# Target attention on eight cores: group 6 in fine loads, the last group in parts of six and seven steps, the last projection by rows

## The diff under test

Group 6 is loaded and transposed in seven loads, as group 7 was. Group 7 is split after 6 steps in place of 8. VectorE makes no copies for the first part any more, and six in place of four for the second. The order of transposes, maxima, weights and scores in groups 6 and 7 is written anew. The projection of groups 0 to 2 stays as it was (`outW` stationary, `ctxT` moving, the result transposed); those of groups 3 to 5 and of groups 6 and 7 have their operands exchanged (`ctxT` stationary, `outW` moving), give rows of the result, and go to banks, copies and stores of their own. The projection of groups 3 to 5 is spread between the last weighted sums and transposes. The host puts the two outputs together.

```diff
@@ -19,11 +19,12 @@
 GROUP = TILES * A * PAIR
 LOADS = [(0, 4), (4, 8), (8, 11), (11, 13)]
 FINE_LOADS = [(0, 2), (2, 4), (4, 6), (6, 8), (8, 10), (10, 12), (12, 13)]
+PROJECTED = 3
 NEG = -3.0e38
 FLOOR = -1.0e37
 
 
-def target_attention(nc, consts, hist, hist_end, mask, yT):
+def target_attention(nc, consts, hist, hist_end, mask, yT, y_rows):
     F32 = mybir.dt.float32
     BF16 = mybir.dt.bfloat16
     I32 = mybir.dt.int32
@@ -31,8 +32,8 @@
     ACT = mybir.ActivationFunctionType
     AX = mybir.AxisListType
 
-    D, B = yT.shape
-    L = mask.shape[1]
+    D = yT.shape[0]
+    B, L = mask.shape
     FULL = L // J
     T = FULL + 1
     END = L - FULL * J
@@ -52,13 +53,17 @@
 
 
     WHOLE = GROUPS - 1
-    UNITS = [(g, 0, T) for g in range(WHOLE)] + [(GROUPS - 1, 0, 8), (GROUPS - 1, 8, T)]
+    UNITS = [(g, 0, T) for g in range(WHOLE)] + [(GROUPS - 1, 0, 6), (GROUPS - 1, 6, T)]
     A1, B1 = WHOLE, WHOLE + 1
 
-    TURNED = [LOADS] * WHOLE + [FINE_LOADS]
+    FINE = GROUPS - 2
+    TURNED = [LOADS if g < FINE else FINE_LOADS for g in range(GROUPS)]
 
     def loads(g):
-        return FINE_LOADS if g == GROUPS - 1 else LOADS
+        return LOADS if g < FINE else FINE_LOADS
+
+    BY_ROWS = [(PROJECTED, 6), (6, GROUPS)]
+    TURNED_COLUMNS = PROJECTED * GROUP
 
     WARM_UPS = 4
     NU = len(UNITS)
@@ -80,13 +85,13 @@
     COPIES = [(tile, a) for tile in range(TILES) for a in range(A)]
 
     def act_copies(u):
-        return {A1: COPIES[0:4], B1: COPIES[0:6]}.get(u, COPIES[0:8])
+        return {B1: COPIES[0:5]}.get(u, COPIES[0:8])
 
     def dve_copies(u):
-        return {A1: COPIES[4:9], B1: COPIES[6:10]}.get(u, [])
+        return {B1: COPIES[5:11]}.get(u, [])
 
     def pool_copies(u):
-        return {A1: COPIES[9:16], B1: COPIES[10:16]}.get(u, COPIES[8:16])
+        return {B1: COPIES[11:16]}.get(u, COPIES[8:16])
 
     ctx = ExitStack()
     with ctx:
@@ -117,8 +122,9 @@
         factor = sb("factor", [P, NU])
         ctx_part = [sb(f"ctx_part{n}", [P, D]) for n in range(len(JOINED))]
         ctx_rows = [sb(f"ctx_rows{k}", [P, D]) for k in range(2)]
-        ctxT = sb("ctxT", [P, GROUPS, TILES * A, H, PAIR])
-        y_out = sb("y_out", [P, B])
+        ctxT = sb("ctxT", [P, H, GROUPS, TILES * A, PAIR])
+        y_out = sb("y_out", [P, TURNED_COLUMNS])
+        y_part = [sb(f"y_part{n}", [(g1 - g0) * GROUP, D]) for n, (g0, g1) in enumerate(BY_ROWS)]
         mask_in = sb("mask_in", [P, CHUNKS, L], I32)
 
         masked = [sb(f"masked{c}", [P, T, PAIR, J], BF16) for c in range(CHUNKS)]
@@ -143,7 +149,7 @@
         ps_product, ps_u = ps_ctx, [ps_y, ps_scores[1]]
 
         x_loaded = [[sem(f"x_loaded{k}_{i}") for i in range(len(LOADS))] for k in range(XBUFS)]
-        fine_loaded = [sem(f"fine_loaded{i}") for i in range(len(FINE_LOADS))]
+        fine_loaded = [[sem(f"fine_loaded{g}_{i}") for i in range(len(FINE_LOADS))] for g in range(FINE, GROUPS)]
         consts_loaded = sem("consts_loaded")
         mask_loaded = sem("mask_loaded")
         ident_zeroed = sem("ident_zeroed")
@@ -190,6 +196,8 @@
         ctxT_copied = sem("ctxT_copied")
         y_ready = sem("y_ready")
         y_copied = sem("y_copied")
+        part_ready = [sem(f"part_ready{n}") for n in range(len(BY_ROWS))]
+        part_copied = [sem(f"part_copied{n}") for n in range(len(BY_ROWS))]
         y_stored = sem("y_stored")
 
         def make_masked(engine, c):
@@ -202,6 +210,10 @@
                                             wrong_half[:, b2:b2 + 1], ALU.is_equal, ALU.max)
             return last
 
+        def part_bank(n):
+            g0, g1 = BY_ROWS[n]
+            return [ps_y, ps_ctx[(WHOLE - 2) % 4]][n][0:(g1 - g0) * GROUP, D * (1 - n) * 2:D * (1 - n) * 2 + D]
+
         def ctx_bank(u):
             return ps_ctx[u % 4][:, 0:D]
 
@@ -221,9 +233,6 @@
             else:
                 engine.wait_ge(ctx_by_act, g + 1)
 
-
-        PROJECTED = [(0, 3), (3, GROUPS)]
-        STORED_EARLY = PROJECTED[-1][0] * GROUP
 
         block = ctx.enter_context(nc.Block())
 
@@ -233,7 +242,7 @@
             def load(g, i):
                 k, (t0, t1) = g % XBUFS, loads(g)[i]
                 whole = min(t1, FULL)
-                loaded = fine_loaded[i] if g == GROUPS - 1 else x_loaded[k][i]
+                loaded = x_loaded[k][i] if g < FINE else fine_loaded[g - FINE][i]
                 if whole > t0:
                     rows = hist[g][t0 * STEP:whole * STEP].rearrange("(p f) -> p f", p=P)
                     sp.dma_start(x[k][:, t0:whole].rearrange("p t s d -> p (t s d)"), rows).then_inc(loaded, 16)
@@ -258,11 +267,13 @@
                     sp.wait_ge(ctx_ready, PARTS[g - XBUFS][-1] + 1)
                 for i in range(len(loads(g))):
                     load(g, i)
-            sp.wait_ge(y_copied, len(PROJECTED) - 1)
-            sp.dma_start(yT[:, 0:STORED_EARLY], y_out[:, 0:STORED_EARLY]).then_inc(y_stored, 16)
-            sp.wait_ge(y_copied, len(PROJECTED))
-            sp.dma_start(yT[:, STORED_EARLY:B], y_out[:, STORED_EARLY:B]).then_inc(y_stored, 16)
-            sp.wait_ge(y_stored, 32)
+            sp.wait_ge(y_copied, 1)
+            sp.dma_start(yT, y_out[:]).then_inc(y_stored, 16)
+            for n, (g0, g1) in enumerate(BY_ROWS):
+                rows = slice((g0 - PROJECTED) * GROUP, (g1 - PROJECTED) * GROUP)
+                sp.wait_ge(part_copied[n], 1)
+                sp.dma_start(y_rows[rows], y_part[n][:]).then_inc(y_stored, 16)
+            sp.wait_ge(y_stored, 16 * (1 + len(BY_ROWS)))
 
 
         @block.gpsimd
@@ -312,8 +323,8 @@
             def transpose_rows(g, t0, t1):
                 k = g % XBUFS
                 load = sum(end <= t0 for _, end in loads(g))
-                if g == GROUPS - 1:
-                    dve.wait_ge(fine_loaded[load], 16)
+                if g >= FINE:
+                    dve.wait_ge(fine_loaded[g - FINE][load], 16)
                 else:
                     dve.wait_ge(x_loaded[k][load], (g // XBUFS + 1) * (32 if t1 == T else 16))
                 if t0 == 0 and g >= 2:
@@ -397,6 +408,10 @@
                     op = nc.vector.scalar_tensor_tensor(ctx_rows[g % 2][:] if last else acc[:], ctx_bank(u),
                                                         factor[:, u:u + 1], acc[:], ALU.mult, ALU.add)
                     op.then_inc(ctx_by_dve if last else part_scaled, 1)
+
+            def copy_part(n):
+                dve.wait_ge(part_ready[n], 1)
+                nc.vector.tensor_copy(y_part[n][:], part_bank(n)).then_inc(part_copied[n], 1)
 
             def transpose_u(c):
                 dve.wait_ge(u_ready, c + 1)
@@ -436,27 +451,25 @@
                 transpose_rows(g, *fourth)
 
             G2, G1 = GROUPS - 2, GROUPS - 1
-            first, second, third, fourth = TURNED[G2]
-            transpose_rows(G2, *first)
-            take_max(G2 - 1)
-            transpose_rows(G2, *second)
-            transpose_probs(G2 - 1)
-            transpose_rows(G2, *third)
-            transpose_rows(G2, *fourth)
-            first, second, *rest, fifth = TURNED[G1]
+            for t0, t1 in TURNED[G2]:
+                transpose_rows(G2, t0, t1)
+                if t1 == 6:
+                    take_max(G2 - 1)
+                if t1 == 8:
+                    transpose_probs(G2 - 1)
+            take_max(G2)
+            first, *rest, sixth, seventh = TURNED[G1]
             transpose_rows(G1, *first)
-            take_max(G2)
-            transpose_rows(G1, *second)
             transpose_probs(G2)
             for t0, t1 in rest[:-1]:
                 transpose_rows(G1, t0, t1)
             take_max(A1)
             transpose_rows(G1, *rest[-1])
             transpose_probs(A1)
-            transpose_rows(G1, *fifth)
+            transpose_rows(G1, *sixth)
+            transpose_rows(G1, *seventh)
             take_max(B1)
             joint_max(G1)
-            copy_weights(A1)
             joint_factors(G1, 0)
             transpose_probs(B1)
             copy_weights(B1)
@@ -464,6 +477,7 @@
             joint_factors(G1, 2)
             joint_factors(G1, 3)
             join_parts(G1)
+            copy_part(0)
 
 
         @block.scalar
@@ -520,12 +534,16 @@
 
             def copy_ctxT(g):
                 act.wait_ge(ctxT_ready, g + 1)
-                nc.scalar.copy(ctxT[:, g].rearrange("p n h b -> p (n h b)"), trans_columns(g)).then_inc(ctxT_copied, 1)
-
-            def copy_y(n):
-                cols = slice(GROUP * PROJECTED[n][0], GROUP * PROJECTED[n][1])
-                act.wait_ge(y_ready, n + 1)
-                nc.scalar.copy(y_out[:, cols], ps_y[:, cols]).then_inc(y_copied, 1)
+                nc.scalar.copy(ctxT[:, :, g].rearrange("p h n b -> p n h b"),
+                               trans_columns(g).rearrange("p (n h b) -> p n h b", h=H, b=PAIR)).then_inc(ctxT_copied, 1)
+
+            def copy_y():
+                act.wait_ge(y_ready, 1)
+                nc.scalar.copy(y_out[:], ps_y[:, 0:TURNED_COLUMNS]).then_inc(y_copied, 1)
+
```

(90 more changed lines are left out.)

## The program it belongs to

```python
B = target_item.shape[0]                    # 2048; history (2048, 200, 128), mask (2048, 200)
q = target_item @ W_q.T
k = history_sequence @ W_k.T
v = history_sequence @ W_v.T                # 4 heads of 32
scores = jnp.einsum('bhd,bhld->bhl', q, k) / SCALE
scores = jnp.where((mask != 0)[:, None, :], scores, -jnp.inf)
attn = jax.nn.softmax(scores, axis=-1)
out = jnp.einsum('bhl,bhld->bhd', attn, v).reshape(B, 128)
return out @ W_o.T                          # float32
```

## Baseline

| | us |
|---|---|
| time, median of 3 runs (104.18 to 104.74) | 104.31 |
| profiled execution: its own time | 104.2 |
| its span on the slowest core (3) | 102.5 |
| spans of the eight cores | 100.9 to 102.5 |
| busy VectorE (DVE) | 77.3 (75%) |
| busy TensorE (PE) | 69.6 (68%) |
| busy ScalarE (ACT) | 39.6 (39%) |
| busy GpSimd (POOL) | 29.3 (29%) |
| share of the transfers of history in the chain that ended last | 48% |

### Profiler output for the unedited kernel

One profiled execution on the slowest core, in us unless ns is written; L12 is line 12 of the kernel. 1 busy time (PEld: TensorE's weight loads), 2 busy tenths in 40 slices (PEclk: granted clock), 3 DMA queues, 4 the chain that ended last, 5 costly groups with the idle time before them and its releaser, 6 DMA issues.

```text
span 102.5 us, 3413 instructions; the slowest of 8 cores (100.9 to 102.5 us)
## 1 busy us (share of the span) xinstructions
PE 69.6 (68%) x1340; PEld 42.7 (42%) x1340; DVE 77.3 (75%) x88; ACT 39.6 (39%) x135; POOL 29.3 (29%) x90
## 2 busy tenths in 40 slices
PE   0056930099106994799499338998999896997950
PEld 0023310032002383339246314295396594886750
DVE  3813949918997699589938998798889899968200
ACT  0072299900037003702460146035434538527421
POOL 5998180000017002600340025004304407153200
PEclk9999995555955599759999997599999999999999
DMA  0999999999999999999999999999999995000001
GB/s 12 272 224 300 284 324 340 296 327 347 350 364 316 312 364 341 340 324 325 338 324 338 336 376 306 328 304 315 277 338 324 358 320 193 10 3 6 6 3 32
DMA packets 6256, 27.17 MB, mean 265 GB/s; under 512 B 864, under 2 KB 1248, under 8 KB 4448
## 3 DMA queue, kind: packets, MB, share of 16 engines
q1 hardware_dynamic: 6240, 26.95, 80.8%
HBM read 26.81 MB, written 0.13 MB: 263 GB/s over the span
## 4 chain that ended last, share of the span: by engine, by line
DMA 48%; PE 24%; DVE 10%; SPq 7%; issue 6%; ACT 2%; DVEq 0%; ACTq 0%
DMA x<-hist 48%; PE ps_scores L642 12%; PE ps_ctx L663 10%; DVE xT L322 7%; SPq L239 5%; DVE negmax L327 2%; PE ps_y L688 1%; SPq L247 1%; DVE probsT L337 1%; SPq L243 1%; PE ps_trans L677 1%; ACT weights L493 0%; SPq L245 0%; DVE ctx_rows L397 0%; ACT probs L477 0%
## 5 line engine op out<-in xcount | busy, mean ns | idle before, releaser
L322 DVE STREAM_TRANSPOSE xT<-x 128x2048 f32<-128x2048 f32 (+3 forms) x35 | 60.8, 1749 | 14.6 <-DMA x<-hist 14.4
L642 PE MATMUL ps_scores<-xT,keys 128*32 128x416 f32 (+5 forms) x448 | 33.0, 443 | 18.7 <-DVE xT L322 18.7
L305 POOL COPY weights<-probsT 32x104 f32<-32x104 f32 (+2 forms) x69 | 17.9, 259 | 62.7 <-DVE probsT L337 60.2
L642 PEld LDWEIGHTS ps_scores<-xT,keys 128*32 128x32 f32 x448 | 13.9, 122 | 33.5 <-issue 32.8
L663 PE MATMUL ps_ctx<-x,weights 128*32 128x128 f32 x832 | 25.4, 274 | 2.4 <-DVE xT L322 1.7
L663 PEld LDWEIGHTS ps_ctx<-x,weights 128*32 128x32 f32 x832 | 22.2, 110 | 4.3 <-issue 3.6
L493 ACT COPY weights<-probsT 32x104 f32<-32x104 f32 (+2 forms) x66 | 17.8, 269 | 12.4 <-DVE probsT L337 11.7
L477 ACT ACTIVATE probs<-ps_scores,negmax 128x416 f32<-128x416 f32 (+2 forms) x9 | 5.1, 570 | 32.3 <-DVE negmax L327 32.2
L540 ACT COPY keys<-x 32x128 f32<-32x128 f32 (+1 forms) x20 | 7.3, 365 | 0.3
L327 DVE TENSOR_REDUCE negmax<-ps_scores 128x1 f32<-128x417 f32 (+2 forms) x9 | 4.7, 518 | 1.2 <-PE ps_scores L642 1.2
L337 DVE STREAM_TRANSPOSE probsT<-probs 128x416 f32<-128x416 f32 (+2 forms) x9 | 4.8, 530 | 0.0
(11 more groups left out here) (55 smaller groups left out, 36.0 us busy)
## 6 DMA issues: line engine op xcount, KB each, us to landing
x<-hist SPq DMA_DIRECT2D x14, 1024.0 KB, 15.3
x<-hist SPq DMA_DIRECT2D x7, 768.0 KB, 17.5
x<-hist SPq DMA_DIRECT2D x6, 512.0 KB, 13.5
x<-hist SPq DMA_DIRECT2D x7, 256.0 KB, 15.5
x<-hist_end SPq DMA_DIRECT2D x8, 128.0 KB, 17.4
x<-consts SPq DMA_DIRECT2D x1, 384.0 KB, 3.9
mask_in<-mask SPq DMA_DIRECT2D x1, 200.0 KB, 10.1
yT<-y_out SPq DMA_DIRECT2D x1, 80.0 KB, 1.6
```

The costliest lines, as they stand in the source:

```text
L305: last = nc.gpsimd.tensor_copy(weights[u % 2][QUAD * a:QUAD * (a + 1), t0:t1, tile, a, :], probsT[u % 2][QUAD * tile:QUAD * (tile + 1), t0 ...
L322: nc.vector.transpose(xT[g % 2][:, t0:t1].rearrange("p t s b j -> p (t s b j)"), x[k][:, t0:t1].rearrange("p t s d -> p (t s d)")).then_in ...
L642: last = nc.tensor.matmul(ps_scores[u % 2][QUAD * tile:QUAD * (tile + 1), span], keys[c][:, b, gc * TILES + tile].rearrange("p a h i -> p ...
```

## A guess before measuring

VectorE was taken to set the end. Some 0.3 us left from the second part's earlier weights after its longer sums, plus 0.3 us from the last projection, made 0.6 us off: 103.7 us, range 103.1 to 104.4.

## Measured

Change in run time: +1.3%.

The changed kernel took 105.55 us (median of 7 runs, 105.06 to 106.72) beside 104.31 us for the kernel before (103.7 to 105.0): 1.0134 of its time, with a 95% interval of 1.009 to 1.0178. The two medians differ by 1.2 us, the ratio stands for 1.4. In some runs, the profiled one among them (core 7, 104.8 us), one core took longer than the others, and ratios leave these runs out.

A forecast was written before the change was run, and what follows sets the result against it.

The forecast's parts named there:

- the last transpose of rows 0.25 us earlier: VectorE, group 7: the 0.23 us wait goes, smaller max and weights' transpose give about 0.1 us; some 0.25 us earlier.
- Group 6's max, priced as about even: VectorE: this max, ahead of group 7's first transpose, waits for TensorE, about even with the 0.34 us load wait it replaces.
- The last max, taken to keep its wait: VectorE, group 7's second part: the sum held no term for a change in this max's wait.
- way to the other side: TensorE's back-to-back last scores and longer second part, and group 6's max waiting: weights 0.7 us later, 104.7 us; slower 0.09.
- The second part's weights 0.5 us earlier: Group 7: earlier last transpose and removed copies, worth only about 0.3 us, make these weights ready about 0.5 us earlier.
- The longer second part: TensorE, group 7: 56 matmuls take 1.86 us where 40 took 1.33; some 0.3 us of the gain stay.
- The last projection, 0.3 us less: TensorE, at the end: 128 moving columns for 160, groups 3 to 5 projected ahead; about 1.1 us for 1.40.
- the store: At the end: the last store is smaller and one more is issued before it; no size given.

## Looking back

### Why the prediction was wrong

The forecast was 103.7 us, 0.6 us less than before; the kernel took 105.55 us, by the ratio 1.34% more (0.9% to 1.78%), outside the range and on the other side. Moments and stretches below are medians over the eight cores, unless core 3 is named.

**The main cause.** The exponential of the last group's first part came too late for its earlier max. ScalarE works in its written order, and the exponential stood behind the copy of group 5's transposed result, before and after the change. TensorE's transpose for that copy stood right behind the first part's scores in the kernel before; the change put it behind group 6's first weighted sums and the second part's first scores. With the split at step 8 the exponential began 0.58 us after the beginning of the max. With the split at step 6 and the new order the max came 1.31 us earlier and the exponential only 0.42 us, and VectorE, which sets the pace there, waited 0.78 us. With the two operations of ScalarE exchanged and nothing else, that wait went, the second part's max came 0.84 us earlier, the median span fell by 0.80 us, and the ratio fell from 1.0134 to 1.0034 (1.0004 to 1.0065). With TensorE's transpose moved ahead in place of that, the trace showed the same gain of 0.9 us between the two maxima. The Trainium skill, "Trainium Architecture — The Big Picture", section "Inside one NeuronCore", says that each engine has its own instruction stream and that they meet only through semaphores; the trace agrees, with ScalarE (core 3) idle for 1.86 us until 88.15 us although the exponential's input was there from about 87.14 us.

**The step that failed: the last transpose of rows 0.25 us earlier.** The prediction took VectorE's work of group 7 as a sum of its own durations and dropped a wait of 0.23 us ahead of the first part's max. That wait did go, and the smaller operations did shrink (the max 0.42 to 0.32 us). But it didn't ask whether the exponential, moved with the max, would still be ready one transpose later: a wait of 0.78 us stood at nothing in the sum. The last transpose ended 0.51 us later (90.31 and 90.82 us). With the exponential put ahead of the copy it ended at 89.98 us, 0.33 us earlier than in the kernel before, so the rest of this step held. Its reason for the wait that went did not: the max stood one transpose behind its last scores in the kernel before as well. What shrank is that last piece of scores, two steps and 0.65 us in place of four and 1.08 us (core 3).

**Group 6's max, priced as about even: right in the net.** Ahead of the first transpose of group 7 it waits 0.74 us for TensorE in place of 0.34 us for the transfer (core 3), and then takes its own 0.5 us before that transpose, which began 0.61 us later (81.33 for 80.72 us). Those 0.5 us no longer stand behind it, so about 0.1 us is lost by this. With parts of eight and five, and this max still early, the last transpose of rows ended at 90.24 us, in place of 90.31 before. Moved back alone it brought nothing (1.0172, 1.0093 to 1.0251), as VectorE then waited longer for the late exponential; moved back together with the earlier exponential it gave 0.9994 (0.9954 to 1.0033), which is not separated from the exponential alone.

**The last max, taken to keep its wait: it waited longer.** It waits 1.04 us for TensorE where it waited 0.74. This is the second thing that the sum left out: with the exponential early, the last transpose came 0.33 us sooner than before the change, and the last max began at 91.02 us, for 91.05. The prediction named TensorE only in its way to the other side, the last two scores back to back, and gave it 104.7 us with the wait at group 6's max and the weights 0.7 us later. The weights did come 0.7 us later (95.50 for 94.79 us), but that is luck: these two causes give 0.3 and about 0.1 us, and the late exponential is the largest. The wait stayed at 0.97 us with the probabilities put between the last two transposes, so the order of VectorE alone isn't its cause. There TensorE worked without a gap, and 32 and 16 matmuls of group 6's weighted sums stood between the last three pieces of scores, where the kernel before has 24 and 8; the last scores began 0.38 us after their rows were ready (90.46 for 90.08 us, core 3), in place of 0.14 us before. The kernel with parts of eight and five has the 24 and 8 again and waits 0.76 us. No run moved those matmuls alone, so this cause is read from the traces and not shown.

**The second part's weights 0.5 us earlier: 0.7 us later.** The removed copies (0.98 us) stood in a stretch in which VectorE would have waited anyway, as the prediction said, and it now waits 0.78 us for the rescaling there. But of the 0.3 us that it counted for them little came: from the beginning of the last max to ready weights it takes 3.65 us, in place of 3.74. The lateness of the weights is inherited from the max.

**The longer second part: right mechanism, right size.** 56 matmuls were put at 1.86 us and took 1.77, in place of 1.33 (core 3). The 0.3 us that TensorE had waited behind the first part's sums was counted as won; the sums began 0.34 us after their weights were ready before, and 0.21 us after them now, so 0.13 us was won. From the second part's max to the join the kernel takes 5.72 us with seven steps, 5.42 before, and 5.41 with five steps put back.

**The last projection, 0.3 us less: right, but not the store.** It took 1.07 us in place of 1.40, and from join to last copy 2.66 in place of 2.98 us. The store then gave back 0.16 us: 32 KB, issued 0.32 us later than the 80 KB before on core 3 (100.92 for 100.60 us), and landing 1.8 us after its issue in place of 1.6. The Trainium skill, "DMA: Bandwidth & Descriptors", section "Anatomy of one DMA — SWDGE (gpsimd) path", puts a fixed cost of about 2.0 us on a transfer that GpSimd issues, most of it the confirmation of the write. These stores are issued by SyncE and took 1.6 and 1.8 us; the trace agrees in kind, as a store less than half as large was no faster.

What stays open: with the exponential early, or with parts of eight and five, the kernel is still at 1.003 of the one before. The terms above (+0.30 for the longer second part, −0.32 for the projection, +0.16 for the store) give 0.14 us for the first, which lies in its interval (0.04 to 0.7 us); for the second, which has no longer part, they would give a small gain, and none was measured (0.9996 to 1.0068).

### What to carry to other kernels

When a change makes an operation earlier, follow what reads its result on every engine, and look at what stands ahead of that reader in its engine's order and what that in turn waits for: an order that costs nothing while its operand comes late can hold all that was won. Where the change also moves what that order waits for, as TensorE's transpose here, ask who stands behind it. Idle time of an engine ahead of an operation is not the same as readiness; here ScalarE was idle for 1.86 us and yet the exponential was late. And a new wait in a profile is not yet a loss: group 6's max waited 0.74 us for TensorE where VectorE (core 3) had waited 0.34 us for a transfer before, and in the kernel with parts of eight and five the last transpose of rows ended no later for it.

### What the runs showed of the hardware

A store of 32 KB in 64 rows took 1.8 us from issue to landing, one of 48 KB in 96 rows, issued 1.4 us ahead of it, and the former one of 80 KB, 1.6 us each (core 3): at these sizes its length didn't follow the bytes. The last projection's eight passes took 1.40 us with 128 stationary and 160 moving columns, and 1.07 us with 64 stationary and 128 moving, a ratio of 0.76 where the moving columns are at 0.80; the two changes were not told apart.
